# A fused adaLN transformer block: the opening's modulation weights in two halves, fillers between matmul groups, new engine orders

### What does this kernel compute?

```python
# x (4, 256, 256), c (4, 256), wmod (256, 6 * 256); 16 heads of 16; hidden size 1024
mod = (_silu(L0_c) @ L0_wmod).reshape(4, 6, 1, -1)
sa, ca, ga, sb, cb, gb = (mod[:, i] for i in range(6))
ga = (2 * (ga >= 0) - 1) * jnp.maximum(jnp.abs(ga), 0.25)      # gb alike
h = _layernorm(x) * (1 + ca) + sa
x = x + ga * attention(h, w_attn, b_attn, w_proj, b_proj)      # causal softmax
h = _layernorm(x) * (1 + cb) + sb
# ffn: weights made ternary in groups of 64 (sign times the group's mean magnitude)
g, u = split(h @ ternary(w_gate_up).T)
x = x + gb * (rms_norm(silu(g) * u) @ ternary(w_proj).T)
```

### Which lines change?

The first 2C columns of `wmod` come in two transfers of 256 KB, the second with a semaphore of its own; the modulation puts one filler matmul (bf16, 512 columns) behind each group but the last, and waits for the second half between them. The transposition of x for batch element 0 goes to banks 2 and 3, no longer waits for the modulation's columns to be copied out, and has three fillers behind it (its semaphore is raised by the last transpose, ahead of them); the modulating steps of ScalarE and VectorE wait for the columns instead. Ten fillers at the start become nine. Besides, ScalarE, VectorE, GpSimd and TensorE get new orders, with steps moved between engines and banks renumbered, over the whole kernel; six fillers come in ahead of the scores by key of batch element 1.

```diff
             def load_wmod(i):
-                cols = slice(0, 2 * C) if i == 0 else slice(2 * C, 6 * C)
+                cols = (slice(0, C), slice(2 * C, 6 * C), slice(C, 2 * C))[i]
...
             load_x(0)
             load_wmod(0)
+            load_wmod(2)
...
             def modulation(n, at):
                 w = REPEATS[n] * B
                 for j in range(2):
+                    if n == 0 and j == 1:
+                        pe.wait_ge(wmod_in[2], 16)
                     for t in range(CT):
...
+                        if n == 0 and (j, t) != (1, CT - 1):
+                            keep_warm(1, NBANKS - 1)
...
             def turn_x(b, at):        # batch element 0
...
                         last = nc.tensor.transpose(...)
+                keep_warm(3, NBANKS - 1)
                 return last
...
# ScalarE
             act.wait_ge(turn_x_done, 1)
-            modulated1(0, 0).then_inc(modulated1_act, 1)
+            act.wait_ge(columns_out_done, 1)
+            modulated1(0, 2).then_inc(modulated1_act, 1)
+            act.wait_ge(project_qk_done, 1)
+            act.wait_ge(bqk_in, 16)
+            heads_out(0, 0, 0).then_inc(heads_out_act, 1)
             act.wait_ge(inverse_deviation1_done, 2)
             normalized1(1).then_inc(normalized1_done, 1)
             act.wait_ge(project_qk_done, 2)
-            act.wait_ge(bqk_in, 16)
             heads_out(0, 1, 1).then_inc(heads_out_act, 1)
+            act.wait_ge(turn_x_done, 2)
+            modulated1(1, 0).then_inc(modulated1_act, 1)
...
# VectorE, around the second batch element's maxima
             split_maxima(1).then_inc(split_maxima_done, 1)
...
             residual(0, 2).then_inc(residual_done, 1)
             dve.wait_ge(residual_done, 1)
             moments2(0).then_inc(moments2_done, 1)
-            magnitudes(2).then_inc(magnitudes_dve, 1)
+            dve.wait_ge(turn_max_done, 2)
+            shift_out(1, 3).then_inc(shift_out_dve, 1)
+            weight_signs(1).then_inc(weight_signs_done, 1)
+            weight_signs(2).then_inc(weight_signs_done, 1)
...
# TensorE
             pe.wait_ge(warm_ready, 1)
-            keep_warm(10, NBANKS - 1)
+            keep_warm(9, NBANKS - 1)
             pe.wait_ge(silu_c_done, 1)
             pe.wait_ge(wmod_in[0], 16)
             modulation(0, 0).then_inc(modulation_done, 1)
...
-            pe.wait_ge(columns_out_done, 1)
-            turn_x(0, 0).then_inc(turn_x_done, 1)
+            turn_x(0, 2).then_inc(turn_x_done, 1)
...
             scores_by_query(0, 0, 2, 4).then_inc(scores_by_query_done, 1)
+            pe.wait_ge(normalized1_done, 2)
+            turn_x(1, 0).then_inc(turn_x_done, 1)
             pe.wait_ge(wv_in, 16)
-            project_v(0, 0).then_inc(project_v_done, 1)
+            project_v(0, 6).then_inc(project_v_done, 1)
...
-            gate_rows(2).then_inc(gate_rows_done, 1)
+            gate_rows(0).then_inc(gate_rows_done, 1)
+            project_qk(1, 0, 1).then_inc(project_qk_done, 1)
...
# gone from between the group sums of the opening, now behind the first scores by key:
-            modulation(1, 0).then_inc(modulation_done, 1)
...
+            scores_by_key(0, 0, 4, 6).then_inc(scores_by_key_done, 1)
+            group_sums(11, 0).then_inc(group_sums_done, 1)
+            pe.wait_ge(scales_out_act, 9)
+            modulation(1, 1).then_inc(modulation_done, 1)
...
             turn_max(1, 3).then_inc(turn_max_done, 1)
-            pe.wait_ge(shift_out_act, 1)
-            pe.wait_ge(residual_done, 1)
-            scores_by_key(1, 0, 2, 6).then_inc(scores_by_key_done, 1)
-            scores_by_key(1, 1, 0, 4).then_inc(scores_by_key_done, 1)
-            pe.wait_ge(magnitudes_dve, 2)
-            pe.wait_ge(exps_done, 9)
-            group_sums(8, 2).then_inc(group_sums_done, 1)
-            group_sums(9, 3).then_inc(group_sums_done, 1)
...
+            pe.wait_ge(shift_out_dve, 1)
+            keep_warm(6, 2)
+            scores_by_key(1, 0, 2, 4).then_inc(scores_by_key_done, 1)
+            pe.wait_ge(normalized1_done, 3)
+            turn_x(2, 0).then_inc(turn_x_done, 1)
+            pe.wait_ge(exps_done, 9)
+            scores_by_key(1, 1, 2, 6).then_inc(scores_by_key_done, 1)
```

More of the change, by code:

```diff
@@ L132, in adaln_block @@
                              "gates_out", "gate_in", "out_sent"))
-        wmod_in = [sem(f"wmod_in{i}") for i in range(2)]
+        wmod_in = [sem(f"wmod_in{i}") for i in range(3)]
         wraw_in = [sem(f"wraw_in{i}") for i in range(QCH)]
@@ L611, in _ @@
-            values_out(1, 5).then_inc(values_out_act, 1)
+            scales_out(5, 6).then_inc(scales_out_act, 1)
+            act.wait_ge(group_sums_done, 7)
+            scales_out(6, 0).then_inc(scales_out_act, 1)
+            act.wait_ge(group_sums_done, 8)
+            scales_out(7, 2).then_inc(scales_out_act, 1)
+            act.wait_ge(project_v_done, 2)
+            values_out(1, 1).then_inc(values_out_act, 1)
+            act.wait_ge(turn_max_done, 1)
+            shift_out(0, 0).then_inc(shift_out_act, 1)
@@ new lines, in _ @@
+            act.wait_ge(scores_by_key_done, 11)
+            exps(2, 2, 0, 0).then_inc(exps_done, 1)
+            exps(2, 2, 1, 6).then_inc(exps_done, 1)
+            act.wait_ge(scores_by_key_done, 12)
+            exps(2, 3, 0, 0).then_inc(exps_done, 1)
+            exps(2, 3, 1, 4).then_inc(exps_done, 1)
+            act.wait_ge(project_qk_done, 8)
+            heads_out(3, 1, 0).then_inc(heads_out_act, 1)
+            act.wait_ge(weigh_values_done, 5)
+            weighed_out(2, 0, 1).then_inc(weighed_out_act, 1)
@@ new lines, in _ @@
+            act.wait_ge(weigh_values_done, 6)
+            weighed_out(2, 1, 2).then_inc(weighed_out_act, 1)
+            act.wait_ge(project_v_done, 4)
+            values_out(3, 3).then_inc(values_out_act, 1)
+            act.wait_ge(turn_max_done, 4)
+            shift_out(3, 0).then_inc(shift_out_act, 1)
+            act.wait_ge(scores_by_key_done, 13)
+            exps(3, 0, 0, 4).then_inc(exps_done, 1)
+            act.wait_ge(turn_y_done, 3)
+            y_out(2, 0).then_inc(y_out_done, 1)
@@ new lines, in _ @@
+            exps(3, 0, 1, 6).then_inc(exps_done, 1)
+            act.wait_ge(modulated2_dve, 1)
+            h2_high(1).then_inc(h2_high_done, 1)
+            act.wait_ge(scores_by_key_done, 14)
+            exps(3, 1, 0, 2).then_inc(exps_done, 1)
+            exps(3, 1, 1, 4).then_inc(exps_done, 1)
+            act.wait_ge(scores_by_key_done, 15)
+            exps(3, 2, 0, 2).then_inc(exps_done, 1)
+            exps(3, 2, 1, 6).then_inc(exps_done, 1)
+            act.wait_ge(scores_by_key_done, 16)
@@ new lines, in _ @@
+            maxima(0, 2, 1, 6).then_inc(maxima_done, 1)
+            dve.wait_ge(project_qk_done, 3)
+            heads_out(1, 0, 1).then_inc(heads_out_dve, 1)
+            dve.wait_ge(scores_by_query_done, 4)
+            maxima(0, 3, 0, 2).then_inc(maxima_done, 1)
+            maxima(0, 3, 1, 4).then_inc(maxima_done, 1)
+            dve.wait_ge(project_qk_done, 4)
+            heads_out(1, 1, 0).then_inc(heads_out_dve, 1)
+            dve.wait_ge(group_sums_done, 1)
+            scales_out(0, 1).then_inc(scales_out_dve, 1)
@@ new lines, in _ @@
+            less_weights(1).then_inc(less_weights_done, 1)
+            dve.wait_ge(project_qk_done, 5)
+            heads_out(2, 0, 0).then_inc(heads_out_dve, 1)
+            dve.wait_ge(less_weights_done, 2)
+            plus_weights(1).then_inc(plus_weights_done, 1)
+            dve.wait_ge(h2_high_done, 1)
+            h2_low(0).then_inc(h2_low_done, 1)
+            dve.wait_ge(scores_by_query_done, 9)
+            maxima(2, 0, 0, 2).then_inc(maxima_done, 1)
+            maxima(2, 0, 1, 6).then_inc(maxima_done, 1)
@@ L1139, in _ @@
+            dve.wait_ge(silus_done, 3)
+            hidden(0, 2, 2).then_inc(hidden_done, 1)
+            dve.wait_ge(scores_by_query_done, 12)
+            maxima(2, 3, 0, 0).then_inc(maxima_done, 1)
+            maxima(2, 3, 1, 6).then_inc(maxima_done, 1)
             dve.wait_ge(project_out_done, 2)
             dve.wait_ge(biased_x_done, 2)
-            residual(1, 0).then_inc(residual_done, 1)
+            residual(1, 4).then_inc(residual_done, 1)
+            dve.wait_ge(maxima_done, 24)
@@ new lines, in _ @@
+            dve.wait_ge(turn_x_done, 4)
+            modulated1(3, 2).then_inc(modulated1_dve, 1)
+            dve.wait_ge(project_qk_done, 7)
+            heads_out(3, 0, 2).then_inc(heads_out_dve, 1)
+            dve.wait_ge(square_sums_done, 1)
+            mean_squares(0, 4).then_inc(mean_squares_done, 1)
+            dve.wait_ge(down_done, 4)
+            gated(0, 3).then_inc(gated_done, 1)
+            dve.wait_ge(gated_done, 1)
+            dve.wait_ge(inverse_rms_done, 1)
+            output(0, 0).then_inc(output_done, 1)
@@ L1211, in _ @@
             dve.wait_ge(biased_x_done, 3)
-            residual(2, 1).then_inc(residual_done, 1)
+            residual(2, 0).then_inc(residual_done, 1)
```

(143 more changed lines are left out.)

902 lines of the change are left out of this document (342 added, 560 removed).

### What did one profiled run look like?

How to read it: one execution, slowest core, us unless ns; L and a number is a source line. 1 busy time by engine, 2 the same in 40 slices (tenths; PEclk the granted TensorE clock), 3 DMA queues, 4 the chain that set the end, 5 groups by cost and what they waited for, 6 DMA issues and landing times.

```text
span 162.6 us, 4475 instructions
## 1 busy us (share of the span) xinstructions
PE 151.7 (93%) x1932; PEld 129.0 (79%) x1934; DVE 118.4 (73%) x222; ACT 92.9 (57%) x149; POOL 89.4 (55%) x94
## 2 busy tenths in 40 slices
PE   6779999999996899999999999989999999999991
PEld 2567676887774578798999899976779999999990
DVE  1449795999989998999961997736533585776744
ACT  3117996989212797524673415688871475855810
POOL 5234269309999857000999400498794304775551
PEclk9999995999999999999999999999999999999998
DMA  5999950060000000000000000000200001000101
GB/s 130 372 392 412 374 163 0 6 264 2 4 0 4 0 4 0 4 0 0 4 0 2 4 0 4 0 4 0 66 3 6 0 4 65 0 0 4 65 0 65
DMA packets 6091, 9.86 MB, mean 61 GB/s; under 512 B 820, under 2 KB 4788, under 8 KB 5688
## 3 DMA queue, kind: packets, MB, share of 16 engines
q1 hardware_dynamic: 5512, 9.50, 16.2%
q10 hardware_dynamic: 560, 0.07, 0.3%
HBM read 8.52 MB, written 1.06 MB: 59 GB/s over the span
## 4 chain that ended last, share of the span: by engine, by line
PE 82%; DVE 8%; ACT 3%; DMA 3%; issue 1%; SPq 0%; DVEq 0%
PE PS L1467 18%; PE PS L1366 9%; PE PS L1485 7%; DVE nparts L874 6%; PE PS L1437 6%; PE PS L1411 5%; PE PS L1384 5%; PE PS L1374 4%; PE PS L1457 3%; PE PS L1345 3%; DMA wmod_sb<-in_wmod 3%; PE PS L1322 2%; PE PS L1392 2%; PE PS L1495 2%; PE PS L1445 2%; ACT probs L517 2%
## 5 line engine op out<-in xcount | busy, mean ns | idle before, releaser
L874 DVE TENSOR_REDUCE nparts<-PS 128x6 f32<-128x768 f32 x32 | 29.0, 950 | 3.7 <-PE PS L1392 3.5
L1467 PE MATMUL PS<-h2p,wguT 128*128 128x256 f32 x240 | 31.0, 286 | 0.0
L1467 PEld LDWEIGHTS PS<-h2p,wguT 128*128 128x128 f32 x240 | 29.5, 191 | 0.3
L517 ACT ACTIVATE probs<-PS 128x768 f32<-128x768 f32 x32 | 24.0, 821 | 4.3 <-PE PS L1420 3.8
L296 POOL TENSOR_TENSOR wg<-wpr,gate 128x512 f32<-128x512 f32 x4 | 10.6, 2672 | 19.8 <-PE PS L1457 13.4
L291 POOL TENSOR_SCALAR_AFFINE_SELECT probs<-probs 128x1024 f32<-128x1024 f32 x12 | 15.1, 1270 | 3.7 <-ACT probs L517 3.7
L312 POOL TENSOR_TENSOR hsq<-hsq 128x512 f32<-128x512 f32 x11 | 15.0, 1363 | 2.7 <-ACT hsq L547 2.4
L533 ACT ACTIVATE sg<-PS 128x512 f32<-128x512 f32 x15 | 8.9, 590 | 13.0 <-PE PS L1467 13.0
L1366 PE MATMUL PS<-hT,wqk 128*128 128x256 f32 x64 | 15.2, 385 | 0.7 <-ACT hT L486 0.7
L242 POOL TENSOR_TENSOR hp<-hb,hp 128x512 fp32r<-128x512 f32 (+1 forms) x7 | 8.8, 1255 | 12.1 <-ACT hp L542 12.0
L921 DVE TENSOR_TENSOR hb<-sg,PS 128x512 f32<-128x512 f32 x15 | 10.2, 684 | 5.3 <-ACT sg L533 5.0
(11 more groups left out here) (132 smaller groups left out, 318.0 us busy)
## 6 DMA issues: line engine op xcount, KB each, us to landing
wraw<-in_w_gate_up SPq DMA_DIRECT2D x2, 1024.0 KB, 10.8
xs<-in_x SPq DMA_DIRECT2D x4, 256.0 KB, 6.3
wmod_sb<-in_wmod SPq DMA_DIRECT2D x1, 1024.0 KB, 10.5
wraw<-in_w_down SPq DMA_DIRECT2D x1, 1024.0 KB, 15.7
gate<-gates SPq DMA_DIRECT2D x1, 1024.0 KB, 4.9
out_x<-ob SPq DMA_DIRECT2D x8, 128.0 KB, 1.9
wmod_sb<-in_wmod SPq DMA_DIRECT2D x1, 512.0 KB, 4.5
wqk<-in_w_attn SPq DMA_DIRECT2D x1, 512.0 KB, 5.9
```

The lines of the kernel that those rows point to most:

```text
L517: return nc.scalar.activation(probs[:, u, 2 * h:2 * h + 2, :], two_banks(at)[:, :, 0:HW], ACT.Exp, scale=SCALE)
L874: return nc.vector.tensor_reduce(nparts[b % 2][:, u, 2 * h:2 * h + 2, 0:3], two_banks(at)[:, :, 0:HW].rearrange("p a (k n) -> p a k n", n= ...
L1467: last = mm(bank(at + g)[:, i * T:(i + 1) * T], wguT[:, n % CT, col:col + P], h2p[:, n // CT, n % CT, :], start=(n == 0), stop=(n == 2 * C ...
```

### What were the times without the change?

| | before |
|---|---|
| runs | 163.03 and 165.24 us |
| profiled execution, its own time | 164.34 us |
| span of its profile | 162.6 us |
| TensorE (PE) busy | 151.7 us, 93% |
| VectorE (DVE) busy | 118.4 us, 73% |
| ScalarE (ACT) busy | 92.9 us, 57% |
| GpSimd (POOL) busy | 89.4 us, 55% |
| chain that ended last | PE 82%, DVE 8%, ACT 3%, DMA 3%, issue 1% |

### What was predicted before the run?

TensorE was taken to bound the kernel (busy 93% of the span, 82% of the chain). From 164.1 us, 0.3 (opening), 0.9 (clock) and 0.3 us (middle) were taken off: 162.6 us, range 159.3 to 165.6.

### What happened to the run time?

Slower: a run takes 1.9% more time than it did.

The kernel after took 167.81 us (median of 11 runs) against 166.06 us for the kernel before on the same chips (10 runs); the ratio is 1.019, interval 1.012 to 1.026. Whether that is over or under 2% stays open. Executions of both kernels vary by some 6 us (163.03 to 169.13 us before, 166.59 to 173.17 us after); the ratios leave out executions more than 1.5% above the fastest of their kernel, and the first profile of the kernel after (span 169.8 us) is such an execution, the second (span 165.8 us) is not.

What follows compares the result with a forecast made beforehand.

Steps and rivals of the forecast that it cites:

- The opening: Start of the kernel: shorter TensorE waits for modulation weights and copied columns, less the fillers' cost; 0 to 0.5 us gained.
- The clock step: Clock dip at 22 to 28 us, costing some 1.8 us, moves with the second modulation; half saved, 0.9 us.
- The middle: From 46 to 58 us: batch element 2 work ready in TensorE's idle time, against fillers and later shift; 0.3 us gained.
- its sentence on the other side: Strongest contrary case: dip moves onto scores by key, fillers and later shift lie wholly on VectorE's chain; 166.5 us.
- the stretch behind 64 us: Behind 64 us TensorE is all but gapless, so no gain was counted there.

### Why was the prediction wrong?

The forecast was 162.6 us against 164.1 us, a gain; measured was a loss of 1.9% (1.2 to 2.6%). The main cause: in the new orders the scores by key of batch element 1 start about 2.7 us later (55.54 us against 52.81 us in the profiles without the 4.0 us idle time described below), because the shift is copied out by VectorE behind residual and moments, and six fillers follow. From the residual to these scores it is 0.93 us in the kernel before; put into the kernel before alone, the late shift and the fillers made it 3.66 us and the kernel 1.6% slower (0.4 to 2.8%, from two executions). It is not the only thing that holds the kernel after at its time: with the delay taken out and GpSimd's gate work held back, the kernel was still 1.8% slower than before (0.8 to 2.8%), as TensorE then waited 2.31 us for VectorE, whose block of weight steps stands ahead of the copy of k, and ran at 0.57 of full clock for the 4 us after.

The opening was predicted to gain 0 to 0.5 us, by shorter waits of TensorE for the modulation weights and the copied columns. Alone in the kernel before it measured 0.997 (0.993 to 1.001); q and k of batch element 0 started at 9.33 us instead of 9.62 us. The estimate agrees with this.

The clock step expected the dip at 22 to 28 us, priced at 1.8 us, to move with the second modulation, onto steps where half of it would be saved: 0.9 us. The direction was right, the sizes were not. The clock fell to half within 1.5 us of the end of the second modulation in five of ten profiles: in both with the old opening, and in three of the seven with the modulation moved, there at 34.6 to 38.7 us, upon scores by key. So the dip does move, but it comes in only a part of the executions, in the kernel before too. Counted from the start of the second modulation, the residual of batch element 0 began 29.12 and 29.11 us later in the two profiles with the dip in the old place and 27.99 us later in the one without: the dip cost 1.1 us. The times say the same: the eight executions of the kernel before with a mean clock of 0.992 to 1.000 took 162.95 to 163.38 us, the ten with 0.985 to 0.990 took 164.25 to 164.97 us. In its new place, with GpSimd's gate work held back, the maxima of batch element 1 began 10.03 us later with it and 9.00 us without: 1.0 us. Next to nothing is saved, then, where the term had 0.9 us. Whether the new fillers of the opening make the dip rarer is not shown: with the opening alone, in the kernel before, four of 11 executions had a mean granted clock below 0.990, in the kernel before ten of 18 had 0.990 or less. In the kernel after a dip also came behind TensorE's idle time for the shift: 0.72 in the window from 52 to 58 us of one profile.

The middle is the step that failed. The prediction summed there "a net gain of 0.3 us": work of batch element 2 would fill TensorE's idle time, and the later shift and the fillers would mostly vanish in it. But the filling work stands in TensorE's order behind the wait for the shift, so it could fill nothing of it. TensorE idled 2.05 us, then ran fillers for 1.24 to 2.32 us, and ScalarE idled 6.90 us or more (1.20 us in the kernel before) until the first scores came. The term was worth 2.7 us of delay, not a gain of 0.3 us: 1.6 us more of waiting for the shift and 1.2 us of fillers, where the clock stayed up. The prediction had both pieces in its sentence on the other side (fillers 1.6 us, later shift about 1 us wholly on the chain, 166.5 us), which is close to the 166.6 to 167.8 us of the executions that the ratio rests on; it was held for unlikely without following which instruction came next in TensorE's order.

The prediction also took the stretch behind 64 us to be free of change. That holds: with GpSimd's gate work held back, the last TensorE matmuls began 105.4 us after the scores by key (160.65 - 55.25), in the kernel before 105.5 us (158.28 - 52.81). The four group sums done earlier might have made it about 1 us shorter (0.27 us each); where that went was not isolated.

Not foreseen at all was the clash of VectorE and GpSimd. In one profile of the kernel after, VectorE's steps beside GpSimd's gate work took 2.29 us instead of 1.22 us each, the maxima of batch element 1 began at 45.7 us instead of 41.2 us, and TensorE idled 4.0 us; in another profile of the same program GpSimd's first instruction was held for 6.71 us instead and VectorE lost nothing. With the gate work held until VectorE's chunk was done, the steps took 1.22 us, and the time no longer jumped: 13 executions of three kernels with the gate work held took 165.69 to 168.08 us, while of the first 13 executions of the kernel after six took 169.8 to 173.2 us. The Trainium skill, page "SBUF — State Buffer", section "Who interferes with whom", says that the two engines share a pair of SBUF ports as an exclusive lock and that issue order decides who blocks. The traces agree that only one of the two gets its way at a time; which one it is changed between executions, and in the first profile both took turns, as GpSimd's instructions were slowed too (2.13 us instead of 1.27 us).

### What carries over to other kernels?

A gap of an in-order engine can be filled only by work that stands in its order ahead of the wait that makes the gap; before an idle window is counted as gained, read which instruction comes next there. Fillers behind a wait are pure cost on the chain unless the clock that they hold is worth more than they take: here they took 1.24 us at best, and with the same idle time in front of them the clock dropped in one of four profiles anyway. In the one profile of the kernel after without them the clock fell 2 us behind the wait, and of the 1.4 us gained 1.2 us went again. Which way fillers pay was not settled by times. When a delay is taken out of a kernel and next to nothing comes back, look for the next wait right behind: freed time moved GpSimd's masks onto VectorE's weight steps, which took 6.27 us instead of 3.56 us for the same three. And before a difference between two profiles is put down to a change, look at the clock of the other executions: the kernel before was profiled in an execution with a dip and a mean clock of 0.985, while eight of 18 other executions had 0.992 to 1.000 and were 1.2 us faster.

### What did the runs show of the hardware?

- VectorE and GpSimd between on-chip tensors: two-input 128x2048 bf16 steps on VectorE took 1.22 us alone and 2.29 us beside GpSimd (a one-input step 0.69 and 1.75 us), or GpSimd's 0.73 us instruction took 6.71 us and VectorE lost nothing. Which of the two happens differs between executions of one program, and put the next landmark 13.0 instead of 9.0 us behind the second modulation.
- TensorE's clock can fall without idle time: in five of ten profiles it fell to half within 1.5 us of the end of sixteen matmuls of 4 columns (1.84 to 1.95 us), with no idle stretch over 0.2 us there; in the other five it did not. The same dip cost 1.1 us in one place and 1.0 us in the other.
- It can also fall behind idle stretches, here of 2.05, 2.31, 2.47, 2.99 and 4.03 us. The Trainium skill, page "TensorE: Matmul & The Clock Gate", section "What's actually happening", says that the throttled state is the default and activity releases it; these five dips agree, while in another profile an idle stretch of 3.23 us left the clock at 2.4 GHz.
- After TensorE's 2.05 us wait for the shift the clock fell to 1.2 GHz in one profile and stayed at 2.4 GHz in three others with the same wait (2.11, 2.06 and 2.05 us): the same gap does not always cost the clock.
